# A cross-attention stage unrolled, its last product cut in four, its key logits issued a slot early, and three operations moved from VectorE to GpSimd

## What was changed

- The hardware loops of `cross_block` are written out.
- Key logits of slot n+1 are issued in slot n, behind the query logits of slot n; `kl` has two PSUM buffers, `ql` one.
- The last product of a tile is issued in four chunks in slots 3 to 6 of the next tile (for the last tile at once); `p_t` and `m_sb` are doubled for it, `p_q` has six blocks instead of eight.
- Squares, norms, spread, residual and layer norm of a tile move to later slots, given by the pairs at the top: the slot in a steady tile, counted from the tile's own first one, and the slot after the last of all for the last tile.
- The keys' bias, the widening of the norms (`rn_wide`) and the layer norm's last pass are issued on GpSimd instead of VectorE.
- The first four comparisons of the next block's weights are spread over four slots at the end.

```diff
-    NQ = SLOTS
+    NQ = SLOTS - 2
+    LATE = 13
+    ATTEND, SQUARE, NORM, SPREAD, REST, ADD, STATS, SCALE, LAST = ((3, 3), (7, 4), (8, 5), (11, 7), (12, 8), (13, 9),
+                                                                   (14, 10), (15, 11), (16, 12))
+    ROOT = (9, 6)
...
-        p_t = sb("p_t", [P, 2, NT, D], F32)
+        p_t = sb("p_t", [P, 2, 2, NT, D], F32)
...
-        kl = ps("kl", [P, D], F32)
-        ql = ps("ql", [P, 2, D], F32)
+        kl = ps("kl", [P, 2, D], F32)
+        ql = ps("ql", [P, D], F32)
...
+        def tile_at(n, steady, last):
+
+
+            j = n - ALL == last and TILES - 1
+            if (n - steady) % SLOTS == 0 and 0 <= (n - steady) // SLOTS - 1 < TILES - 1:
+                j = (n - steady) // SLOTS - 1
+            return None if j is False else j
+
         def schedule(eng, slot):
-
-            def tile(i, slots):
-                for s in range(slots):
-                    slot(i, s, i * SLOTS + s)
-
-            tile(0, SLOTS)
-            tile(1, SLOTS)
-            with eng.Fori(2, TILES - 1) as i:
-                tile(i, SLOTS)
-            tile(TILES - 1, SLOTS)
-            tile(TILES, SLOTS)
-            tile(TILES + 1, SLOTS)
+            for n in range(ALL + LATE):
+                slot(n // SLOTS, n % SLOTS, n)
...
+            def key_logits(n):
+                seq, t, b = n // NT, n % NT, n // NT % 2
+                pe.wait_ge(m["c_split"], seq + 1)
+                reached(pe, m["k_exped"], n - 1)
+                for part, w in enumerate((wqk_hi, wqk_lo)):
+                    last = nc.tensor.matmul(kl[:, n % 2, :], w[:, 1, t * P:(t + 1) * P], cs[:, b, :],
+                                            start=(part == 0), stop=(part == 1))
+                last.then_inc(m["k_logits"], 1)
+
+            def attend(j, c):
+
+                if c == 0:
+                    pe.wait_ge(m["m_scaled"], 2 * j + 2)
+                    pe.wait_ge(m["qt_copied"], SLOTS * (j + 1))
+                    reached(pe, m["squared"], j)
+                for b in range(2):
+                    last = nc.tensor.matmul(ob[b * XD:(b + 1) * XD, :], m_sb[:, j % 2, b, c, :], p_t[:, j % 2, b, c, :],
+                                            start=(c == 0), stop=(c == NT - 1))
+                if c == NT - 1:
+                    last.then_inc(m["o_done"], 1)
...
+                    pe.wait_ge(m["x_split"], 2 * i + b + 1)
+                    reached(pe, m["q_shifted"], n)
                     for part, w in enumerate((wqk_hi, wqk_lo)):
-                        last = nc.tensor.matmul(kl[:], w[:, 1, t * P:(t + 1) * P], cs[:, b, :],
-                                                start=(part == 0), stop=(part == 1))
-                    last.then_inc(m["k_logits"], 1)
-                    pe.wait_ge(m["x_split"], 2 * i + b + 1)
-                    reached(pe, m["q_shifted"], n - 1)
-                    for part, w in enumerate((wqk_hi, wqk_lo)):
-                        last = nc.tensor.matmul(ql[:, s % 2, :], xs[:, b, t * P:(t + 1) * P], w[:, 0, :],
+                        last = nc.tensor.matmul(ql[:], xs[:, b, t * P:(t + 1) * P], w[:, 0, :],
                                                 start=(part == 0), stop=(part == 1))
                     last.then_inc(m["q_logits"], 1)
+                if live(n, 0, ALL - 1):
+                    key_logits(n + 1)
...
-                if s == 3 and live(n, SLOTS, ALL):
-                    pe.wait_ge(m["m_scaled"], seq)
-                    pe.wait_ge(m["qt_copied"], n - NT + 1)
-                    reached(pe, m["squared"], i - 1)
-                    attend().then_inc(m["o_done"], 1)
-                if s == 5 and live(n, SLOTS, ALL):
-                    pe.wait_ge(m["squared"], i)
-                    pe.wait_ge(m["m_scaled"], 2 * i)
-                    for j in range(NT):
-                        last = nc.tensor.matmul(nb[:, 2 * j:2 * j + 2], sq[:, j * P:(j + 1) * P], half_of[:],
+                for c in range(NT):
+                    j = tile_at(n, ATTEND[0] + c, ATTEND[1])
+                    if j is not None:
+                        attend(j, c)
+                j = tile_at(n, *NORM)
+                if j is not None:
+                    pe.wait_ge(m["squared"], j + 1)
...
+                j = tile_at(n, *SPREAD)
+                if j is not None:
+                    pe.wait_ge(m["rn_done"], j + 1)
+                    pe.wait_ge(m["m_scaled"], min(2 * j + 4, 2 * TILES))
...
-                    dve.wait_ge(m["k_maxed"], n + 1)
-                    reached(dve, m["k_exped"], n)
-                    nc.vector.tensor_scalar(k_bias[:], k_neg[:], k_scale, None, ALU.mult).then_inc(m["k_biased"], 1)
...
-                if isinstance(n, int) and n == ALL + 3:
-                    for q in range(EARLY):
-                        compare(nc, dve, nc.vector, keep, q)
-                    for q in range(EARLY):
-                        quantise(nc, dve, keep, q)
...
-                if s == 7 and live(n, SLOTS, ALL):
-                    dve.wait_ge(m["rn_raw"], i)
-                    reached(dve, m["rb_done"], i - 1)
-                    nc.vector.tensor_copy(rn_wide[:].rearrange("p j (b o) -> p (j b) o", b=2),
-                                          rn[:, :, None].to_broadcast([P, SLOTS, XD])).then_inc(m["rn_done"], 1)
...
-                if s == 7 and live(n, 2 * SLOTS, ALL):
-                    dve.wait_ge(m["rstd_done"], i - 1)
-                    nc.vector.tensor_scalar(x2_rows[:, bass.ds(i - 2, 1), :].rearrange("p t d -> p (t d)"), z[:],
-                                            mv[:, 0:1], rstd[:], ALU.subtract, ALU.mult).then_inc(m["y_done"], 1)
+                if 4 <= n - ALL < 4 + EARLY:
+                    compare(nc, dve, nc.vector, keep, n - ALL - 4)
...
-                if s == 4 and live(n, SLOTS, ALL):
-                    act.wait_ge(m["o_done"], i)
-                    reached(act, m["attended"], i - 1)
-                    reached(act, m["ss_done"], i - 1)
+                j = tile_at(n, *SQUARE)
+                if j is not None:
+                    act.wait_ge(m["o_done"], j + 1)
+                    reached(act, m["attended"], j)
...
+                if live(n, 0, ALL):
+                    pool.wait_ge(m["k_maxed"], n + 1)
+                    reached(pool, m["k_exped"], n)
+                    nc.gpsimd.tensor_scalar(k_bias[:], k_neg[:], k_scale, None, ALU.mult).then_inc(m["k_biased"], 1)
...
-                    split(i, 1, n - 1)
-                if s == 6 and live(n, 0, ALL - SLOTS):
-                    split(i + 1, 0, n - 1)
-                if s == 2 and live(n, 2 * SLOTS, ALL):
-                    pool.wait_ge(m["attended"], i - 1)
-                    pool.wait_ge(m["xr_in"], 16 * (i - 1))
-                    reached(pool, m["y_done"], i - 2)
+                    split(i, 1, n - 1, n + 1)
+                if s == 5 and live(n, 0, ALL - SLOTS):
+                    split(i + 1, 0, n - 1, n + 1)
+                j = tile_at(n, *ROOT)
+                if j is not None:
+                    pool.wait_ge(m["ss_copied"], j + 1)
+                    nc.gpsimd.tensor_tensor(rn[:], ss[:], half8[:], ALU.pow).then_inc(m["rn_raw"], 1)
+                    pool.wait_ge(m["rn_raw"], j + 1)
+                    reached(pool, m["rb_done"], j)
+                    nc.gpsimd.tensor_copy(rn_wide[:].rearrange("p j (b o) -> p (j b) o", b=2),
+                                          rn[:, :, None].to_broadcast([P, SLOTS, XD])).then_inc(m["rn_done"], 1)
+                j = tile_at(n, *ADD)
...
+                j = tile_at(n, *LAST)
+                if j is not None:
+                    pool.wait_ge(m["rstd_done"], j + 1)
+                    nc.gpsimd.tensor_scalar(x2_rows[:, j, :], z[:], mv[:, 0:1], rstd[:], ALU.subtract, ALU.mult
+                                            ).then_inc(m["y_done"], 1)
```

More of the change, by code:

```diff
@@ L900, in cross_block @@
         g_t = sb("g_t", [P, XH * XD], F32)
-        m_sb = sb("m_sb", [P, 2, NT, XD], F32)
+        m_sb = sb("m_sb", [P, 2, 2, NT, XD], F32)
         o_sb = sb("o_sb", [P, D], F32)
@@ L968, in residual_rows, with tile @@
                 sp.dma_start(x_res[:], rows_of(x1_dram)[i]).then_inc(m["xr_in"], 16)
-            def tile(i, first, last):
-                if not first:
-                    residual_rows(i - 1)
[L973 to L977, removed]
+            def tile(i):
+                context_columns(i, 1)
+                if i < TILES - 1:
+                    rows_in(i + 1)
+                    context_columns(i + 1, 0)
+                if i > 0:
+                    residual_rows(i - 1)
             context_columns(0, 0)
@@ L984, in _ @@
             sp.dma_start(keep["down_s"][:], ins["down_s"].to_broadcast([P, D])).then_inc(m["tables_in"], 16)
-            tile(0, True, False)
+            tile(0)
             for q in range(RAW):
                 sp.dma_start(keep["raw"][:, q, :], ffn_chunk(ins, q)).then_inc(keep["raw_in"][q], 16)
```

(133 more changed lines are left out.)

21 lines of the change are left out of this document (9 added, 12 removed).

## The program it belongs to

```python
qh = jnp.einsum('bcn,oc->bon', q, Wq).reshape(b, HEADS, DIM_HEAD, -1)
kh = jnp.einsum('bcn,oc->bon', k, Wk).reshape(b, HEADS, DIM_HEAD, -1)
vh = jnp.einsum('bcn,oc->bon', v, Wv).reshape(b, HEADS, DIM_HEAD, -1)
qh = jax.nn.softmax(qh, axis=-2) * SCALE
kh = jax.nn.softmax(kh, axis=-1)
context = jnp.einsum('bhdn,bhen->bhde', kh, vh)
out = jnp.einsum('bhde,bhdn->bhen', context, qh)
out = out.reshape(b, HIDDEN, -1)
out = jnp.einsum('bcn,oc->bon', out, Wo) + bo[None, :, None]
norm = jnp.maximum(jnp.sqrt(jnp.sum(out * out, axis=1, keepdims=True)), 1e-12)
return out / norm * g * np.sqrt(DIM)
...
x = _layernorm(x + cross, axis=-1)
```

## The kernel as it stood

| what | value |
|---|---|
| median of 3 runs | 1031.96 us (1030.91 to 1033.08) |
| the profiled execution, its time | 1030.78 us |
| the profiled execution, its span | 1029.0 us |
| busy shares of the span: PE, DVE, ACT, POOL | 90%, 76%, 61%, 47% |
| first and last start of `k_neg`, 64 of them | 584.8 and 824.3 us |
| first load of the next block's input transposes (`tx`) | 850.41 us |
| last product `ob` of the last tile: start, length | 835.04 us, 3.65 us |
| granted TensorE clock, 614 to 824 us | 1.00 |
| granted TensorE clock, 824 to 845 and 845 to 870 us | 0.92 and 0.80 |

### One profiled run, no edit

How to read it: one execution, slowest core, us unless ns; L and a number is a source line. 1 busy time by engine, 2 the same in 40 slices (tenths; PEclk the granted TensorE clock), 3 DMA queues, 4 the chain that set the end, 5 groups by cost and what they waited for, 6 DMA issues and landing times. The chain is left out here.

```text
span 1029.0 us, 24694 instructions
## 1 busy us (share of the span) xinstructions
PE 924.6 (90%) x9038; PEld 612.5 (60%) x9038; DVE 778.5 (76%) x1511; ACT 627.3 (61%) x1598; POOL 485.7 (47%) x404
## 2 busy tenths in 40 slices
PE   0459989999999999999999599989889959999997
PEld 0447767777777777777776255555555534444443
DVE  6679989999677777867676398888988866866544
ACT  2368878878666666666666287877878723343200
POOL 1558868888622232223222244545545438964000
PEclk9989999999999999999999799999999988999999
DMA  8745554552212232313100130111011004431011
GB/s 322 244 148 167 161 191 150 165 159 85 66 40 84 97 119 75 94 42 105 43 12 32 42 123 27 43 38 38 5 41 41 17 11 125 141 92 52 1 41 42
DMA packets 46792, 90.59 MB, mean 88 GB/s; under 512 B 6048, under 2 KB 12064, under 8 KB 46688
## 3 DMA queue, kind: packets, MB, share of 16 engines
q1 hardware_dynamic: 45008, 87.76, 27.0%
q10 hardware_dynamic: 1680, 1.44, 0.4%
HBM read 84.82 MB, written 4.36 MB: 87 GB/s over the span
## 5 line engine op out<-in xcount | busy, mean ns | idle before, releaser
L462 PE MATMUL pj<-keep_xt_hi,keep_weights 128*128 128x128 f16 x2560 | 232.6, 221 | 28.6 <-PEq L68 12.0
L462 PEld LDWEIGHTS pj<-keep_xt_hi,keep_weights 128*128 128x128 f16 x2560 | 196.7, 99 | 49.2 <-issue 42.4
L462 PE MATMUL pj<-keep_xt_lo,keep_weights 128*128 128x128 f16 x1280 | 224.5, 221 | 0.0
L815 POOL TENSOR_TENSOR rot<-by_cos,by_sin 128x640 f32<-128x640 f32 x64 | 108.3, 1692 | 234.1 <-DVE by_sin L569 234.1
L532 PE MATMUL oacc<-keep_weights,c_hi 128*128 128x512 f16 x512 | 152.3, 379 | 2.2 <-DVE c_lo L678 2.2
L742 ACT ACTIVATE by_sin<-pj 64x256 f32<-64x256 f32 (+1 forms) x256 | 110.4, 431 | 40.4 <-PE pj L462 35.5
L462 PEld LDWEIGHTS pj<-keep_xt_lo,keep_weights 128*128 128x128 f16 x1280 | 126.6, 99 | 0.0
L1306 POOL TENSOR_TENSOR p_q<-p_q,q_rcp 128x512 f32<-128x512 f32 x64 | 66.7, 1043 | 99.5 <-DVE q_rcp L1141 97.7
L767 ACT ACTIVATE probs<-probs,neg_max 128x64 f32<-128x64 f32 x256 | 85.9, 336 | 27.4 <-DVE neg_max L658 22.9
L532 PE MATMUL oacc<-keep_weights,c_lo 128*128 128x512 f16 x256 | 97.0, 379 | 0.0
L854 POOL TENSOR_SCALAR keep_below<-keep_raw,keep_thr 128x512 bf16<-128x512 f32 x44 | 78.7, 1800 | 26.6 <-DVE keep_ternary L862 25.5
(11 more groups left out here) (216 smaller groups left out, 2399.9 us busy)
## 6 DMA issues: line engine op xcount, KB each, us to landing
keep_weights<-in_w_int SPq DMA_DIRECT2D x28, 640.0 KB, 5.6
keep_raw<-in_ffn_w SPq DMA_DIRECT2D x48, 256.0 KB, 2.7
keep_ffn_in<-scale_scratch SPq DMA_DIRECT2D x30, 256.0 KB, 3.5
keep_ffn_in<-in_ffn_w SPq DMA_DIRECT2D x24, 256.0 KB, 3.7
keep_wqk_lo<-scale_scratch SPq DMA_DIRECT2D x15, 256.0 KB, 4.3
keep_x_out<-scale_scratch SPq DMA_DIRECT2D x14, 256.0 KB, 3.3
keep_wqk_hi<-in_ffn_w SPq DMA_DIRECT2D x12, 256.0 KB, 3.6
keep_wqk_lo<-in_ffn_w SPq DMA_DIRECT2D x12, 256.0 KB, 4.0
```

The lines of the kernel that those rows point to most:

```text
L462: last = nc.tensor.matmul(pj[:, out:out + HD], w[:, g, k, at:at + HD], xs[:, k * P:(k + 1) * P], start=(k == 0 and part == 0), stop=(k == ...
L815: nc.gpsimd.tensor_tensor(rot[:].rearrange("p (b h q) -> p h b q", b=2, h=GH + 1), by_cos[:].rearrange("p (h b q) -> p h b q", h=GH + 1, b=2),
```

## Timing with the edit

The edit cost 1.3% of the run time.

The changed kernel takes 1045.62 us (median of 4 runs, 1040.84 to 1047.49), the kernel before 1031.43 us in the same comparison: ratio 1.0128, 95% interval 1.0107 to 1.0149. It is slower by about 14 us; 1022 us was forecast. The profiled executions took 1044.41 us (span 1042.3) and 1030.78 us (span 1029.0).

What follows compares the result with a forecast made beforehand. VectorE and TensorE were taken to wait for each other, with TensorE's 27.1 us as a tile's floor. From 1031.96 us, 12 us less over eight tiles and 2 us more drain gave 1022 us, range 1009 to 1034 us.

Steps and rivals of the forecast that it cites:

- The price of the late biases: Cross-stage slots: biases queued behind GpSimd's other work delay the exponential and the key logits, costing 1 to 2 us a tile.
- slot 1 as the worst: GpSimd in slot 1: normalisation, two subtractions, root and widening, 6.1 us before the next slot's bias, where a slot lasts 3.80 us.
- The gain of the rest: Cross-stage tiles: early key logits, chunked last product and less VectorE work save at most 2.9 us a tile; half was expected.
- 2.9 us a tile as room: Cross-stage tile: the most that could go above TensorE's floor, 2.9 us a tile, about 23 us over eight tiles.
- The floor of 27.1 us: Cross-stage tile: TensorE keeps its work, so its 27.1 us busy time was taken as the least a tile can last.
- The relief of VectorE: Cross-stage tile: VectorE loses eight biases, the widening and the last pass, about 3 us a tile, falling to some 23 us.
- The drain: After the last slot: about 2 us longer, from squares waiting for the previous tile's spread and GpSimd's slower widening and last pass.
- The way to the other side: Late biases stop the chain in slots 1 and 5, 3 us a tile; with the longer drain about 1035 us; slower 0.17.

## Afterwards

### Why the prediction was wrong

The changed kernel took 1045.6 us against 1031.4 us, where 1022 us (1009 to 1034) had been forecast.

**The main cause.** Moving the keys' bias to GpSimd put a 0.29 us operation, on which every slot's exponential hangs, behind GpSimd's longer work in program order: subtractions, root and widening in slot 1, subtractions and residual addition in slot 5. ScalarE waited up to 3.2 us for it, and TensorE's next key logits up to 1.3 us for ScalarE. With the bias alone back on VectorE the kernel took 1029.8 us, 15.8 us less: in the profiled pair 12.2 us less in the slots and 4.0 us less in the drain, the latter by TensorE's clock and not by the bias, as is shown below. With the bias left on GpSimd, but the root a slot later and the addition ahead of the subtractions, it took 1031.7 us. Since both give back 14 to 16 us, it was the place in the queue and not the handover to a third engine. The two moves do nothing else: with the bias on VectorE the slots took 231.1 us with them and 230.8 us without.

**The slots, tile by tile.** The time from the key maximum of a tile's first slot to that of the next tile's, in us, from the starts in the four traces:

| tile | before | the change | bias back on VectorE | bias on GpSimd, two works moved |
|---|---|---|---|---|
| 1 | 26.7 | 27.4 | 27.5 | 27.4 |
| 2 | 30.8 | 27.5 | 27.4 | 27.5 |
| 3 | 31.1 | 31.8 | 30.4 | 30.4 |
| 4 to 7, each | 31.1 | 31.9 | 29.7 | 29.8 |
| 8 (7 slots) | 26.7 | 29.0 | 26.6 | 26.9 |

**The price of the late biases** had been put at 1 to 2 us a tile, with slot 1 as the worst. On average it held: the slots took 243.0 us with the change and 230.8 with the bias back, 12.2 us over eight tiles or 1.5 us a tile. But it is uneven: nothing in the first two tiles, where GpSimd has only the subtractions ahead of a bias, and 2.2 us in a steady tile (31.9 against 29.7 us), once root, widening and residual addition run too. And slot 1 wasn't worse in everything: in a steady tile ScalarE waited 2.4 us for the bias that follows slot 1's work and 3.2 us for the one that follows slot 5's, and TensorE then waited 1.3 and 0.5 us for ScalarE.

**The gain of the rest was mis-sized, and this step failed first.** The sum took 2.9 us a tile as room down to TensorE's 27.1 us, and expected a net gain of 1.5 us beside late biases of 1 to 2 us: the rest had to bring 2.5 to 3.5 us a tile, the whole room and more. With the bias back on VectorE, all the rest of the change took the slots only from 239.5 to 230.8 us: 8.7 us or 1.1 us a tile, and 1.35 us in a steady tile (31.06 to 29.71 us). The floor of 27.1 us was TensorE's busy time in a window of 30 us and not in a tile; in a steady tile it was 28.3 us before (27.3 of 30 us on average from 644 to 794 us) and 28.6 us with the bias back (28.87 of 30 us). So the room was 2.8 us, close to what had been counted, because the tile had been taken too short as well; but 1.1 us of it stayed as idle time of TensorE, and its work grew by 0.3 us (the last product, 3.65 us in one piece, stands in the trace as four chunks of 1.08 us that overlap a little with what follows). What holds the last 1.1 us isn't shown. So the net is 1.1 - 1.5 = -0.4 us a tile, 3.5 us lost in all, where a gain of 12 us had stood in the sum.

**The relief of VectorE** had been counted as about 3 us a tile. It was there (26.1 to 22.9 us busy in 30) and worth nothing for the bias: with the two works moved, VectorE was busy 24.7 of 30 us with the bias on GpSimd and 26.3 us with it on VectorE, and the slots took 231.3 and 231.1 us.

**The drain**, from the last key maximum to the next block's first input transpose, had been put at 2 us more; it grew by 9.7 us, from 26.1 to 35.8 us. From the last key maximum on, the two traces give: 2.6 us more until the last product starts; 1.9 us more for the product (5.58 against 3.65 us), with TensorE's granted clock at 0.50 for part of it; 1.9 us between its end and the squares, which now wait for the spread and the scaling of the tile before; 3.2 us from there on, in which the widening took 1.15 us (0.43 before), the root 2.13 (1.65 before) and the last pass 2.08 us on GpSimd (0.55 us on VectorE). The order and the slower engine had been named, at 2 us; together they are 5. The clock hadn't been counted at all. The windows of the change's drain show it, below them those of the drain before (busy time of TensorE, its loads, VectorE, ScalarE, GpSimd; then the granted clock):

```profile
827.00:831.00 4.00, 2.98 (x29) 1.95 (x28) 3.78 (x11) 2.14 (x5) 1.49 (x3) 1.00 0.01 2
831.00:835.00 4.00, 2.90 (x27) 2.38 (x27) 2.05 (x7) 2.76 (x6) 4.00 (x4) 0.97 0.00 0
835.00:839.00 4.00, 3.22 (x16) 2.85 (x14) 0.00 (x0) 1.58 (x3) 2.71 (x3) 0.50 0.00 0
839.00:843.00 4.00, 2.74 (x10) 1.20 (x11) 2.07 (x7) 0.00 (x0) 0.00 (x0) 0.50 0.00 0
843.00:847.00 4.00, 4.00 (x17) 1.25 (x14) 0.00 (x0) 0.00 (x0) 0.00 (x0) 0.75 0.00 0
```

```profile
824.00:828.00 4.00, 3.00 (x29) 2.12 (x29) 3.90 (x10) 2.53 (x5) 1.04 (x1) 1.00 0.02 4
828.00:832.00 4.00, 3.02 (x26) 2.35 (x27) 2.36 (x9) 2.37 (x4) 3.16 (x3) 1.00 0.00 0
832.00:836.00 4.00, 2.74 (x20) 1.97 (x22) 2.42 (x7) 0.60 (x1) 0.14 (x1) 1.00 0.27 66
```

After two windows with TensorE interrupted (2.98 and 2.90 of 4 us) the clock is at its lower level, 1.2 GHz, 7 us after the last key maximum; before, it stood at 1.00 through windows that were no fuller (3.00, 3.02 and 2.74 us) and fell some 17 us after the last key maximum, behind the last product. In the kernel with the bias alone back it also held through the product:

```profile
825.00:829.00 4.00, 2.08 (x16) 1.85 (x18) 1.26 (x4) 1.12 (x2) 2.46 (x3) 1.00 0.00 0
829.00:833.00 4.00, 4.00 (x22) 1.52 (x18) 0.80 (x4) 0.00 (x0) 0.00 (x0) 1.00 0.00 0
```

The Trainium skill, page TensorE: Matmul & The Clock Gate, section "What's actually happening", says that "the default state is throttled, and activity releases the throttle"; the trace agrees in that the clock was at 0.50 in the thinly filled drain and rose again in the window that the last product filled (4.00 of 4 us). What decides the instant of the fall isn't shown.

What the clock costs is seen in two kernels with the bias on VectorE, one with the two works moved and one without, whose slots took 231.1 and 230.8 us. Their drains took 37.3 and 31.8 us. The clock fell some 6 us after the last key maximum in the one and some 19 us after it in the other; the last product began 13.9 and 11.4 us after that maximum and took, the shorter drain's first:

```profile
828.75 3.65 PE L1014 MATMUL ob<-p_t,m_sb 128*64 128x512 f32 x16
828.28 6.54 PE L1014 MATMUL ob<-p_t,m_sb 128*64 128x512 f32 x16
```

That is 5.4 of the 5.5 us. So of the 9.7 us by which the change's own drain grew, an estimate from these drains gives 4 us to the clock (35.8 - 31.8) and nearly 6 us to the order and the slower engine (31.8 - 26.1). The four kernels with slots of 230 to 231 us (bias back on VectorE; bias and last pass back, with the spread ahead of the last product in the drain; the two works moved, with the bias on either engine) show the same in their times: of their 40 executions the 15 with a mean granted clock of 0.965 to 0.968 took 1032.5 to 1035.6 us, the 25 with 0.970 to 0.976 took 1026.2 to 1032.1 us, 4.2 us less on average; the average of the 25, 1029.6 us, is about 2 us below the kernel before. The four medians, 1029.8 to 1031.8 us, differ mainly by how many executions were of which kind, and the split of the change's 14 us into slots and drain holds only for the profiled pair.

That the drain's remaining excess cancels the slots' gain of 8.7 us fits these four kernels, whose ratios to the kernel before are 0.998 to 1.000. Gain and excess belong together in part: 3.4 of the 8.7 us come in the second tile (30.8 to 27.4 us), in which the changed order doesn't yet do the squares, norms and layer norm that it has moved to later slots, and which it has to do after the last slot. No run put the whole drain back, so this is argued and not shown.

**The way to the other side had been named rightly**: late biases in slots 1 and 5 alike take the whole gain, and with a longer drain the kernel takes 1035 us. Its price of 3 us a tile was too high (1.5 on average, 2.2 in a steady tile), and it was still 10 us short, since the gain that it was set against was too large and the drain too short.

### What to carry to other kernels

Before a short operation of the critical chain moves to a less busy engine, write down what that engine has ahead of it in program order, slot by slot: a share of 47% busy says nothing where 3.7 us of other work stands before 0.3 us. If it must stand there, move the long works behind the short one; here two moves were worth nearly as much as taking the bias back (13.9 and 15.8 us). Count an engine's floor and its room in the same steady tile, read from the starts in the trace and not from an average that contains the filling of the pipeline, and don't expect the whole room to be filled. Price the drain on its own, because there neither an order nor a slower engine is hidden.

### What the runs showed of the hardware

GpSimd's cost depends on the operation much more than on its size: the root of 128x8 values took 1.67 us, the normalisation of 128x512, a multiplication, 1.04 us. Widening 128x8 to 128x512 took 0.61 us there and 0.84 us on VectorE in the middle of the stage, but 1.15 and 0.43 us for the last tile, in the drain; a `tensor_scalar` of 128x512 with two per-partition scalars took 2.09 us there and 0.55 us on VectorE. The Trainium skill, page GPSIMD Engine Reference, section "4.1 Engine selection", calls one-input operations on GpSimd "roughly line-rate"; the copy bears it out in the middle of the stage and not in the drain, the `tensor_scalar` doesn't, and the measurement decides. Why the same copy took 0.61 and 1.15 us isn't shown.

With the last pass alone back on VectorE, the granted clock fell for a while within the busy stage (0.94 over 704 to 734 us) with TensorE busy 27.08 of 30 us there and 2.97 of 4 us just before the fall (712 to 716 us). Waits may so cost TensorE twice, once as idle time and once as a lower clock, though no run isolates it; in the changed kernel itself the clock stayed at 1.00 over both windows shown.
